# A decoder on 8 cores: softmax normalisation moved from the probabilities to the product with v

## The chip, the cores and the metric

The kernel runs on all 8 cores of one Trainium2 chip. Each core has five engines with a queue of instructions each: TensorE (PE in the rows; its weight loads are PEld), VectorE (DVE), ScalarE (ACT), GpSimd (POOL) and SyncE (SP), which here starts the transfers from HBM. The engines meet at semaphores only. The metric is the time of the slowest core in device microseconds, the median of the runs shown. The cores never wait for each other.

## The reference, cut to what matters

Two decoder layers on a batch of 4 sequences of 512 tokens with 512 features. The change lies in the first attention of the first layer, and nowhere else:

```
q = q * cos + rotate_half(q) * sin              # 16 heads of 32
k = k * cos + rotate_half(k) * sin
scores = einsum('bhqd,bhkd->bhqk', q, k) * scale
scores = where(causal, -inf, scores)
attn = softmax(scores, axis=-1)
out = einsum('bhqk,bhkd->bhqd', attn, v)
x = layernorm(x + out.transpose(0, 2, 1, 3).reshape(batch, seq_len, emb) @ Wout.T)
```

After it come a mixing attention with a context, a gated feed-forward with 4-bit weights, a linear attention, a selective scan and a second feed-forward, each with a layer norm.

## The kernel before, in words

Two cores share one sequence; each computes the whole first attention of its sequence (4 tiles of 128 query tokens, called 0 to 3, all 16 heads). Everything stays in SBUF. The order of all instructions is written out by hand; no planner sets it. PSUM has 8 banks of 128 x 512 numbers, and `first_plan` lists which product goes to which bank, in the order of use: whoever writes a bank next waits until its reader has released it (`wait_free`), and readers wait until it is full (`wait_full`).

The attention runs over **units**. A unit is one query tile and one pair of heads; there are 32 (`UNIT`, line 188). Units 0 to 15 alternate between tile 2 (even units) and tile 1 (odd units), units 16 to 31 between tile 3 and tile 0. The mask is causal, so tile t looks at t + 1 key tiles. Tiles 2 and 3 are *long* units (each head has its own PSUM bank), tiles 1 and 0 *short* (both heads share a bank). The last units of tiles 2, 1, 3, 0 are units 14, 15, 30, 31; tiles have *places* 0, 1, 2, 3 in that order.

All engines walk through the same **steps**; in step n

- TensorE makes the scores of unit n (`scores`, lines 407 and 408: product and mask), later turns the probabilities of an older unit so that keys lie on partitions (`turn_probabilities`, line 419, 128x128 transposes), and multiplies those of a still older unit with v (`weighted_values`, line 439: 128x32 weights, 128 columns, into 32 partitions of bank 6 or 7). In short units the second head's scores come behind the product with v.
- VectorE takes the negative row maxima (`maxima`, lines 666 and 671), the reciprocal of the row sums of the unit before (line 685), copies some turned probabilities (line 676), and does one of the three stages of unpacking a piece of the feed-forward's 4-bit weights (lines 810, 814, 817), 11 pieces in steps 1 to 35.
- ScalarE takes the exponentials with their row sums (`exponentials`, line 559) and copies the other turned probabilities (lines 568, 572).
- GpSimd multiplies the probabilities of the unit before by the reciprocals (line 751), and `turn_probabilities` waits for that.

When a tile's last unit u is through the product with v, ScalarE copies the result (`r_ah`, line 583), VectorE takes the rounding remainder (`r_al`, line 691) and thereby releases the PSUM bank; TensorE waits for this release before it starts the product with v of the tile that follows in that bank (units 16 and 17). In step u + 7 TensorE projects with the output weights (`project`, lines 109 to 111, 12 matmuls), VectorE adds the residual (line 697) and takes the norm's moments; in step u + 9 the norm is written (line 149). Before the change the distances are TURN = 3, WEIGH = 5, PROJECT = 7, WRITE = 9. In step 36 (FIRST_INPUT) TensorE starts on the input product of the scan (`scan_input`, line 923), whose remaining parts come after the last projection, and after them line 166 turns the normed tokens, for which the norm must be written.

Of the kernel before, what the change touches and what calls it, by code (L numbers as in the profile page):

```python
# [7 lines left out]
F32 = mybir.dt.float32  # L8
# [13 lines left out]
P = 128  # L22
# [5 lines left out]
H = 16  # L28
# [161 lines left out]

TURN, WEIGH, PROJECT, WRITE = 3, 5, 7, 9
STEPS = UNITS + WRITE + 1
# [42 lines left out]
def first_plan(k):  # L235
# [5 lines left out]
    for step in range(STEPS):  # L241
        if step < UNITS:
            order += [(("S", step, j), (j if is_long(step) else 2)) for j in range(2)]
        if ended(step - PROJECT):
            tile, place = ended(step - PROJECT)
            order.append((("y", tile), 2 if place % 2 else 5))
        if 0 <= step - TURN < UNITS:
            u = step - TURN
            order += [(("PT", u, j), (3 + j if is_long(u) else 5)) for j in heads_apart(u)]
# [25 lines left out]
    (k.r_xh_ok, k.r_w_hi_ok, k.r_wq_hi_ok, k.r_wq_lo_ok, k.r_wk_lo_ok, k.r_wv_lo_ok, k.r_wo_lo_ok, k.r_q_rot_ok,  # L275
     k.r_k_rot_ok, k.r_hi_ok, k.r_q_lo_ok, k.r_k_lo_ok, k.r_neg_max_ok, k.r_inv_sum_ok, k.r_p_ok, k.r_ah_ok,
     k.ident_in, k.rope_in, k.mask_in, k.m_w_in, k.m_ctx_in, k.m_neg_max_ok, k.m_inv_ok, k.m_a_ok) = k.sems(
        "r_xh_ok", "r_w_hi_ok", "r_wq_hi_ok", "r_wq_lo_ok", "r_wk_lo_ok", "r_wv_lo_ok", "r_wo_lo_ok",
        "r_q_rot_ok", "r_k_rot_ok", "r_hi_ok", "r_q_lo_ok", "r_k_lo_ok", "r_neg_max_ok", "r_inv_sum_ok",
        "r_p_ok", "r_ah_ok", "ident_in", "rope_in", "mask_in", "m_w_in", "m_ctx_in", "m_neg_max_ok",  # L280
        "m_inv_ok", "m_a_ok")
# [38 lines left out]
def first_tensor(k, pe):  # L320
# [90 lines left out]
    def turn_probabilities(u):  # L411
        qt = UNIT[u][0]
        pe.wait_ge(k.r_p_ok, u + 1)
        for j in range(2):
            tag, out = ("PT", u, j if is_long(u) else 0), head_place(k, plan, "PT", u, j)
            if j in heads_apart(u):
                plan.wait_free(pe, tag)
            for kt in range(qt + 1):
                done = nc.tensor.transpose(out[:, kt * P:(kt + 1) * P], k.r_p[:, u % 4, j, kt * P:(kt + 1) * P],  # L419
                                           k.ident[:])  # L420
            if is_long(u):
                plan.filled(done, tag)
        if not is_long(u):
            plan.filled(done, tag)

    def weighted_values(u):
# [8 lines left out]
        for kt in range(qt + 1):  # L435
            for j in range(2):
# [4 lines left out]
                                        k.r_pT[:, u % 2, j, kt * P:(kt + 1) * P], start=kt == 0, stop=kt == qt)  # L441
        plan.filled(done, ("PV", u))

    def project(qt, place):
# [17 lines left out]
    for step in range(STEPS):  # L462
# [10 lines left out]
        if step < UNITS and not is_long(step):  # L473
            scores(step, 1)
        if ended(step - PROJECT):
            project(*ended(step - PROJECT))
# [6 lines left out]
def first_scalar(k, act):  # L483
# [90 lines left out]
    for step in range(STEPS):  # L574
        if step == LAST_TURN:
            turned_heads(NT - 1)
        if step < UNITS:
            exponentials(step)
        if 0 <= step - TURN < UNITS:
            copy_turned(step - TURN)  # L580
        if ended(step - WEIGH):
            plan.wait_full(act, ("PV", step - WEIGH))
            nc.scalar.copy(k.r_ah[:, ended(step - WEIGH)[1] % 2, :], plan.psum(("PV", step - WEIGH))).then_inc(k.r_ah_ok, 1)
        if step == FIRST_INPUT:
            begin_convolution(k, act, 0)


def first_vector(k, dve):
# [89 lines left out]
    def invert_sums(u):  # L678

        qt, pair = UNIT[u]  # L680
        for j in range(2):
            plan.wait_released(dve, ("S", u, j))
        if u >= 2:
            dve.wait_ge(k.r_p_ok, u - 1)
        nc.vector.reciprocal(k.r_inv_sum[:, u % 2, :], k.r_row_sum[:, qt, 2 * pair:2 * pair + 2]).then_inc(  # L685
            k.r_inv_sum_ok, 1)

# [15 lines left out]
    for step in range(STEPS):  # L703
        if step == LAST_TURN:
            turned_heads(NT - 1)
        if step < UNITS:
            maxima(step)
        if 1 <= step <= UNITS:
            invert_sums(step - 1)
        if ended(step - WEIGH) and step >= UNITS:  # L710
            attended_low(step - WEIGH)
        if 0 <= step - TURN < UNITS and is_long(step - TURN) and UNIT[step - TURN][1] not in SCALAR_COPIES:
            copy_turned(step - TURN)
        if ended(step - PROJECT):
            add_residual(*ended(step - PROJECT))
        if ended(step - WEIGH) and step < UNITS:
            attended_low(step - WEIGH)
        if ended(step - WRITE):
# [11 lines left out]
def first_gpsimd(k, pool):  # L730
# [14 lines left out]
    for step in range(STEPS):  # L745
        if 1 <= step <= UNITS:
            u = step - 1
            cols = (UNIT[u][0] + 1) * P
            pool.wait_ge(k.r_inv_sum_ok, u + 1)
            p = k.r_p[:, u % 4, :, 0:cols]  # L750
            nc.gpsimd.tensor_tensor(p, p, k.r_inv_sum[:, u % 2, :, None].broadcast_to([P, 2, cols]),  # L751
                                    ALU.mult).then_inc(k.r_p_ok, 1)
        if ended(step - PROJECT):
            norm_rstd(k, pool, 0, ended(step - PROJECT)[1])
# [1064 lines left out]
def build(nc, d):  # L1819
    k = Kernel(nc, d)  # L1820
    with ExitStack() as ctx:
# [23 lines left out]
        k.r_row_sum = keep("r_row_sum", [P, NT, H], F32)  # L1845
        k.r_inv_sum = keep("r_inv_sum", [P, 2, 2], F32)
        k.m_bias = keep("m_bias", [P, 2], F32)
# [177 lines left out]
```

## Time and profile before

| | |
|---|---|
| median of 2 runs | 498.28 us (497.46 to 499.1) |
| profiled execution | 497.47 us, span 495.8 us on its slowest core (core 1) |
| spans of the 8 cores | 491.2 to 495.8 us |
| busy share of the span | PE 89%, PEld 59%, DVE 76%, ACT 51%, POOL 41% |
| chain of waits by engine | PE 57%, DVE 20%, issue 12%, ACT 5%, POOL 3% |
| POOL line 751 (the multiplication) | 51.1 us in 32 instructions |
| attention steps on core 1 | about 75 to 172 us of the span |

A busy share is the part of the span in which an engine had an instruction running. The chain of waits follows the last instruction back to what released it, again and again; only what lies on it sets the end. Idle time in a row (in square brackets, or behind the second bar) names what ended it.

### The profile page before, as it was taken

Reading aid. Unit: us, or ns where it says so; the run is one execution under the profiler, and the core shown is the slowest. Engines: PE = TensorE matmul, PEld = TensorE weight load, DVE = VectorE, ACT = ScalarE, POOL = GpSimd, SP = SyncE. Lnnn points to the kernel's source line nnn. Section 1 sums busy time; section 2 is a strip of 40 time slices with the busy share of each in tenths; the row PEclk is TensorE's granted clock in tenths of the full one; section 3 lists DMA queues with packets and bytes.
Section 4 is the critical chain, followed back from the end, with each engine's and each line's share of the span. In section 5 each row is a group of like instructions: output and inputs, shape, how many; then the busy total and the mean of one; then the engine's idle time right before and its main releaser. Section 6 shows DMA issues by size and latency. Waiting matters only on the chain.

```text
span 495.8 us, 7145 instructions; the slowest of 8 cores (491.2 to 495.8 us)
## 1 busy us (share of the span) xinstructions
PE 439.0 (89%) x2088; PEld 292.8 (59%) x2088; DVE 374.6 (76%) x556; ACT 254.6 (51%) x431; POOL 201.8 (41%) x154
## 2 busy tenths in 40 slices
PE   2889987998889999689999999996899677999995
PEld 2558875766667643334444444443678454999994
DVE  1568559998589788698999989996899665544643
ACT  2564445876456374849677887430325531335330
POOL 0045445886356112344364665567365461000001
PEclk9799999999888999779999999998799796999999
DMA  7900027464136407000000600000035030346301
GB/s 196 314 10 1 1 50 147 129 129 122 42 75 210 102 0 182 11 1 0 0 2 25 251 1 1 1 0 1 1 127 212 0 128 0 128 152 231 128 1 42
DMA packets 11669, 39.12 MB, mean 79 GB/s; under 512 B 2016, under 2 KB 2400, under 8 KB 10352
## 3 DMA queue, kind: packets, MB, share of 16 engines
q1 hardware_dynamic: 11632, 38.67, 26.3%
q8 instruction: 18, 0.29, 0.2%
q14 instruction: 19, 0.16, 0.1%
HBM read 38.14 MB, written 0.52 MB: 78 GB/s over the span
## 4 chain that ended last, share of the span: by engine, by line
PE 57%; DVE 20%; issue 12%; ACT 5%; POOL 3%; DMA 1%; DVEq 1%; POOLq 0%; ACTq 0%; SPq 0%
PE psum L968 15%; PE psum L109 7%; PE psum L110 7%; PE psum L111 7%; PE psum L997 3%; DVE s_state L1145 3%; PE psum L365 3%; ACT r_p L559 2%; DVE l_phi L1499 2%; PE psum L439 2%; DVE s_decay L1127 2%; PE psum L407 2%; PE psum L923 1%; DVE r_neg_max L666 1%; DVE x L149 1%
## 5 line engine op out<-in xcount | busy, mean ns | idle before, releaser
L968 PE MATMUL psum<-f_xT,f_w 128*128 128x512 f32 x176 | 80.5, 611 | 2.1 <-ACT f_xT L1095 2.1
L138 POOL TENSOR_TENSOR var_eps<-mean_var,ln_eps 128x1 f32<-128x1 f32 x20 | 9.8, 488 | 129.2 <-DVE mean_var L131 129.2
L751 POOL TENSOR_TENSOR r_p<-r_p,r_inv_sum 128x768 f32<-128x768 f32 (+3 forms) x32 | 51.1, 1610 | 27.3 <-DVE r_inv_sum L685 26.6
L968 PEld LDWEIGHTS psum<-f_xT,f_w 128*128 128x128 f32 x176 | 33.3, 194 | 43.0 <-issue 43.0
L1289 POOL TENSOR_TENSOR s_decay<-s_decay,s_u 128x1024 f32<-128x1024 f32 x16 | 34.9, 2179 | 45.6 <-DVE s_state L1145 32.0
L559 ACT ACTIVATE r_p<-psum,r_neg_max 128x384 f32<-128x384 f32 (+3 forms) x64 | 33.5, 530 | 29.4 <-DVE r_neg_max L666 17.5
L1107 ACT ACTIVATE s_decay<-s_dt,s_a 128x512 f32<-128x512 f32 x64 | 40.9, 714 | 9.2 <-DVE s_state L1145 9.1
L1297 POOL TENSOR_TENSOR s_y<-s_y,s_state 128x1024 f32<-128x1024 f32 x16 | 38.4, 2403 | 11.8 <-DVE s_state L1155 11.7
L982 PE MATMUL psum<-f_down,f_hT 128*128 128x512 f32 x88 | 39.3, 598 | 0.0
L1145 DVE TENSOR_TENSOR_SCAN s_state<-s_decay,s_state 128x1028 f32<-128x1028 f32 x16 | 37.1, 2321 | 0.7
L109 PE MATMUL psum<-w_xl,w_hi 128*128 128x256 f32 x128 | 37.1, 289 | 0.0
L110 PE MATMUL psum<-w_xh,w_lo 128*128 128x256 f32 x128 | 36.2, 283 | 0.0
L111 PE MATMUL psum<-w_xh,w_hi 128*128 128x256 f32 x128 | 36.2, 283 | 0.0
L1750 ACT CAST w_hi<-w_raw 128x3072 fp32r<-128x3072 f32 x8 | 22.0, 2763 | 23.9 <-PE psum L111 23.9
L407 PE MATMUL psum<-r_ks,r_qs 128*128 128x384 f32 (+3 forms) x64 | 24.6, 408 | 6.6 <-ACT r_p L559 2.4
L982 PEld LDWEIGHTS psum<-f_down,f_hT 128*128 128x128 f32 x88 | 16.3, 190 | 19.9 <-issue 19.9
L439 PE MATMUL psum<-r_pT,r_v 128*32 128x128 f32 x320 | 24.6, 285 | 3.8 <-ACT r_pT L568 2.0
L109 PE MATMUL psum<-r_w_lo,r_xh 128*128 128x512 f32 x48 | 20.6, 428 | 6.9 <-DVE r_w_lo L596 4.8
L1127 DVE SCALAR_TENSOR_TENSOR s_decay<-s_decay,psum 128x256 f32<-128x256 f32 x64 | 23.1, 417 | 3.6 <-POOL s_decay L1289 3.5
L419 PE MATMUL psum<-ident,r_p 128*128 128x128 f32 x160 | 24.5, 286 | 0.8 <-POOL r_p L751 0.8
L109 PEld LDWEIGHTS psum<-w_xl,w_hi 128*128 128x128 f32 x128 | 24.7, 193 | 0.8 <-issue 0.5
L110 PEld LDWEIGHTS psum<-w_xh,w_lo 128*128 128x128 f32 x128 | 24.6, 192 | 0.7 <-issue 0.5
(202 smaller groups left out, 1096.0 us busy)
## 6 DMA issues: line engine op xcount, KB each, us to landing
w_raw<-in_w_chunks SPq DMA_DIRECT2D x8, 1536.0 KB, 6.6
f_words<-in_f_words SPq DMA_DIRECT2D x17, 512.0 KB, 5.2
f_scales<-in_f_scales SPq DMA_DIRECT2D x17, 256.0 KB, 5.1
r_raw<-in_wqkv SPq DMA_DIRECT2D x3, 1024.0 KB, 13.2
l_raw<-in_l_w SPq DMA_DIRECT2D x4, 768.0 KB, 9.2
x<-in_x SPq DMA_DIRECT2D x4, 256.0 KB, 4.7
r_raw_o<-in_wout SPq DMA_DIRECT2D x1, 1024.0 KB, 14.4
l_wo_raw<-in_l_wo SPq DMA_DIRECT2D x1, 1024.0 KB, 4.9
```

What stands on the lines that cost most here:

```text
L109: nc.tensor.matmul(out, w_hi, x_lo, start=start, stop=False)
L110: nc.tensor.matmul(out, w_lo, x_hi, start=False, stop=False)
L111: return nc.tensor.matmul(out, w_hi, x_hi, start=False, stop=stop)
L407: nc.tensor.matmul(out, k.r_qs[:, head, q], k.r_ks[:, head, 0:cols], start=True, stop=False)
L559: plan.released(nc.scalar.activation(k.r_p[:, u % 4, j, 0:cols], head_place(k, plan, "S", u, j), ACT.Exp, bias=k.r_neg_max[:, u % 2, j:j + 1],
L751: nc.gpsimd.tensor_tensor(p, p, k.r_inv_sum[:, u % 2, :, None].broadcast_to([P, 2, cols]), ALU.mult).then_inc(k.r_p_ok, 1)
L968: done = nc.tensor.matmul(plan.psum((what, t)), k.f_w[:, col:col + P], k.f_xT[:, c, :], start=c == 0, stop=c == NE - 1)
L982: done = nc.tensor.matmul(plan.psum(("y", tt)), k.f_hT[:, t, tt * P:(tt + 1) * P], k.f_down[:, col:col + E], start=t == 0, stop=t == FT - 1)
L1107: done = nc.scalar.activation(k.s_decay[:, n % DECAYS, :, t, 1:], k.s_dt[:, t, :].rearrange("p (h l) -> p h l", h=2), ACT.Exp, scale=k.s_a ...
L1145: k.nc.vector.tensor_tensor_scan(flat, k.s_decay[:, n % DECAYS, 1].rearrange("p t l -> p (t l)"), flat, 0.0, ALU.mult, ALU.add).then_inc(k ...
L1289: k.nc.gpsimd.tensor_tensor(before, before, k.s_u[:, :, 0:BEFORE], ALU.mult).then_inc(k.s_weighed_ok, 1)
L1297: k.nc.gpsimd.tensor_tensor(k.s_y[:], k.s_y[:], k.s_state[:, n % STATES, :, 1:], ALU.add).then_inc(k.s_added_ok, 1)
```

## The change

Probabilities are no longer multiplied by the reciprocals. They go unnormalised into the product with v, and a tile's finished product is multiplied once. Per query tile, with u its last unit:

- Step u + 1: VectorE takes one reciprocal of all 16 row sums of the tile (before: one of 2 sums per unit).
- Step u + 3 (SPREAD): TensorE makes 16 matmuls (`spread_inverses`), one per head: the head's column of reciprocals, repeated 32 times, is the weight and the identity the moving side, so that the reciprocals of 128 tokens stand in 32 partitions. They go to bank 5 (places 0, 2) or bank 2 (places 1, 3). ScalarE copies them to `summed`.
- Step u + 4: VectorE multiplies the product with v by that copy, in its PSUM bank (`scale_attended`). Step u + 5: ScalarE copies (`r_ah`), then VectorE takes the remainder.
- GpSimd's multiplication of the probabilities is gone. TURN goes from 3 to 2 and WEIGH from 5 to 4, so a long unit's transposes and product now fall in a step with long scores. PROJECT and WRITE stay; FIRST_INPUT comes a step earlier.

```diff
-TURN, WEIGH, PROJECT, WRITE = 3, 5, 7, 9
+TURN, SPREAD, WEIGH, SCALE, PROJECT, WRITE = 2, 3, 4, 5, 7, 9
@@ first_plan
+        if ended(step - SPREAD):
+            tile, place = ended(step - SPREAD)
+            order.append((("inv", tile), 2 if place % 2 else 5))
@@ turn_probabilities
-        pe.wait_ge(k.r_p_ok, u + 1)
         for j in range(2):
             tag, out = ("PT", u, j if is_long(u) else 0), head_place(k, plan, "PT", u, j)
+            plan.wait_released(pe, ("S", u, j))
@@ TensorE
+    def spread_inverses(qt, place):
+        pe.wait_ge(k.r_inv_sum_ok, place + 1)
+        plan.wait_free(pe, ("inv", qt))
+        for head in range(H):
+            f, row = head // HPT, head % HPT * HD
+            done = nc.tensor.matmul(plan.psum(("inv", qt))[row:row + HD, f * P:(f + 1) * P],
+                                    k.r_inv_sum[:, place % 2, head:head + 1].broadcast_to([P, HD]), k.ident[:],
+                                    start=True, stop=True)
+        plan.filled(done, ("inv", qt))
@@ TensorE, in a step, between the short second scores and project
+        if ended(step - SPREAD):
+            spread_inverses(*ended(step - SPREAD))
@@ ScalarE, in a step, between exponentials and copy_turned
+        if ended(step - SPREAD):
+            qt, place = ended(step - SPREAD)
+            plan.wait_full(act, ("inv", qt))
+            norm_wait_slot(k, act, 0, place)
+            plan.released(nc.scalar.copy(k.summed[:, place % 2, :], plan.psum(("inv", qt))), ("inv", qt))
...
-        if ended(step - WEIGH):
-            plan.wait_full(act, ("PV", step - WEIGH))
+        if ended(step - SCALE):
+            qt, place = ended(step - SCALE)
+            act.wait_ge(k.r_scaled_ok, place + 1)
@@ VectorE
+    def scale_attended(u):
+        qt, place = ended(u)
+        plan.wait_released(dve, ("inv", qt))
+        plan.wait_full(dve, ("PV", u))
+        nc.vector.tensor_tensor(plan.psum(("PV", u)), plan.psum(("PV", u)), k.summed[:, place % 2, :],
+                                ALU.mult).then_inc(k.r_scaled_ok, 1)
...
-        if 1 <= step <= UNITS:
+        if ended(step - 1):
             invert_sums(step - 1)
-        if ended(step - WEIGH) and step >= UNITS:
-            attended_low(step - WEIGH)
+        if ended(step - WEIGH):
+            scale_attended(step - WEIGH)
@@ GpSimd, in a step
-        if 1 <= step <= UNITS:
-            u = step - 1
-            cols = (UNIT[u][0] + 1) * P
-            pool.wait_ge(k.r_inv_sum_ok, u + 1)
-            p = k.r_p[:, u % 4, :, 0:cols]
-            nc.gpsimd.tensor_tensor(p, p, k.r_inv_sum[:, u % 2, :, None].broadcast_to([P, 2, cols]),
-                                    ALU.mult).then_inc(k.r_p_ok, 1)
```

**TensorE in step 17** (rows: line, operation, output <- inputs, shape, repeats). Before: scores of unit 17, product with v of unit 12, second scores, transposes of unit 14, scores of unit 18:

```order
L407 MATMUL psum<-r_ks,r_qs 128x128
L408 MATMUL psum<-mask_b,ident_b 128x128
L439 MATMUL psum<-r_pT,r_v 32x128 x6
L407 MATMUL psum<-r_ks,r_qs 128x128
L408 MATMUL psum<-mask_b,ident_b 128x128
L419 MATMUL psum<-ident,r_p 128x128 x6
L407 MATMUL psum<-r_ks,r_qs 128x512
```

With the change, the same step; the 16 small matmuls stand ahead of the transposes of unit 15, which go to the same bank 5:

```order
L410 MATMUL psum<-r_ks,r_qs 128x128
L411 MATMUL psum<-mask_b,ident_b 128x128
L442 MATMUL psum<-r_pT,r_v 32x128 x4
L410 MATMUL psum<-r_ks,r_qs 128x128
L411 MATMUL psum<-mask_b,ident_b 128x128
L453 MATMUL psum<-ident,r_inv_sum 32x128 x16
L422 MATMUL psum<-ident,r_p 128x128 x4
L410 MATMUL psum<-r_ks,r_qs 128x512
```

The short unit's transposes and product now stand in the short step, and the small matmuls come between them and the scores.

**TensorE in steps 20 and 21.** Before (the third row group is the product of unit 15, the last one that uses bank 7 for tile 1; the x8 is unit 16's, the first that needs bank 6 released):

```order
L407 MATMUL psum<-r_ks,r_qs 128x512
L408 MATMUL psum<-mask_b,ident_b 128x128
L439 MATMUL psum<-r_pT,r_v 32x128 x4
L419 MATMUL psum<-ident,r_p 128x128 x2
L407 MATMUL psum<-r_ks,r_qs 128x128
L408 MATMUL psum<-mask_b,ident_b 128x128
L439 MATMUL psum<-r_pT,r_v 32x128 x8
L407 MATMUL psum<-r_ks,r_qs 128x128
L408 MATMUL psum<-mask_b,ident_b 128x128
L109 MATMUL psum<-r_wo_lo,r_ah 128x512
```

With the change:

```order
L410 MATMUL psum<-r_ks,r_qs 128x512
L411 MATMUL psum<-mask_b,ident_b 128x128
L442 MATMUL psum<-r_pT,r_v 32x128 x8
L422 MATMUL psum<-ident,r_p 128x128 x8
L410 MATMUL psum<-r_ks,r_qs 128x128
L411 MATMUL psum<-mask_b,ident_b 128x128
L442 MATMUL psum<-r_pT,r_v 32x128 x2
L410 MATMUL psum<-r_ks,r_qs 128x128
L411 MATMUL psum<-mask_b,ident_b 128x128
L109 MATMUL psum<-r_wo_lo,r_ah 128x512
```

Unit 16's product with v moved from step 21 to step 20, and unit 17's (x2) from behind the projection, in step 22, to ahead of it.

**VectorE in steps 18 to 20.** Before (L671 is the maxima of step 19, L691 the remainders of places 0 and 1):

```order
L666 TENSOR_REDUCE r_neg_max<-psum 128x1 x2
L685 RECIPROCAL r_inv_sum<-r_row_sum 128x2
L817 SCALAR_TENSOR_TENSOR f_w<-f_words,f_scales 128x1024
L671 TENSOR_REDUCE r_neg_max<-psum 128x2
L685 RECIPROCAL r_inv_sum<-r_row_sum 128x2
L676 COPY r_pT<-psum 128x512
L691 TENSOR_TENSOR r_al<-psum,r_ah 128x512
L810 TENSOR_SCALAR f_words<-f_words,f_shift 128x1024
L666 TENSOR_REDUCE r_neg_max<-psum 128x1 x2
L685 RECIPROCAL r_inv_sum<-r_row_sum 128x2
L691 TENSOR_TENSOR r_al<-psum,r_ah 128x512
```

With the change (L711 is the multiplication in PSUM, L717 the remainder):

```order
L688 TENSOR_REDUCE r_neg_max<-psum 128x1 x2
L711 TENSOR_TENSOR psum<-psum,summed 128x512
L698 COPY r_pT<-psum 128x512
L836 SCALAR_TENSOR_TENSOR f_w<-f_words,f_scales 128x1024
L693 TENSOR_REDUCE r_neg_max<-psum 128x2
L711 TENSOR_TENSOR psum<-psum,summed 128x512
L717 TENSOR_TENSOR r_al<-psum,r_ah 128x512
L829 TENSOR_SCALAR f_words<-f_words,f_shift 128x1024
L688 TENSOR_REDUCE r_neg_max<-psum 128x1 x2
L717 TENSOR_TENSOR r_al<-psum,r_ah 128x512
```

Both remainders stay in steps 19 and 20, each with a multiplication one step ahead of it, while the products that wait for them come a step earlier.

## Rows read from the trace of the kernel before

**Rows 1.** Busy time by stretch: us, PE, PEld, DVE, ACT, POOL (count), PEclk, DMA.

```profile
82.40:113.00 30.60, 28.16 (x261) 20.88 (x260) 29.76 (x55) 22.24 (x72) 23.85 (x14) 1.00 0.47 112
113.00:132.90 19.90, 16.00 (x115) 12.05 (x116) 14.13 (x28) 11.16 (x34) 10.55 (x7) 0.91 0.33 80
132.90:159.10 26.20, 22.99 (x190) 17.38 (x189) 23.12 (x42) 14.63 (x47) 14.90 (x13) 0.87 0.51 139
```

**Rows 2.** VectorE's unpacking: durations ns min/median/max; then 82.4 to 113 us, busy us, mean ns.

```profile
L810 DVE TENSOR_SCALAR f_words<-f_words,f_shift x17: 679/754/2080, 77.8 to 260.5; 128x1024 int32<-128x1024 int32 x16, 128x512 int32<-128x512 int32 x1
L817 DVE SCALAR_TENSOR_TENSOR f_w<-f_words,f_scales x11: 1199/1481/2319, 85.1 to 162.7; 128x1024 f32<-128x1024 f16 x11
...
L817 DVE SCALAR_TENSOR_TENSOR f_w<-f_words,f_scales 128x1024 f32<-128x1024 f16 x5 | 7.6, 1521 | 0.0
L814 DVE TENSOR_SCALAR f_words<-f_words 128x1024 int32<-128x1024 int32 x5 | 4.9, 986 | 0.0
L810 DVE TENSOR_SCALAR f_words<-f_words,f_shift 128x1024 int32<-128x1024 int32 x4 | 4.5, 1128 | 0.0
```

**Rows 3.** VectorE in order of time: start us, us.

```profile
82.39 1.01 DVE L666 TENSOR_REDUCE r_neg_max<-psum 128x1 f32<-128x384 f32 x2
...
99.50 0.15 DVE L685 RECIPROCAL r_inv_sum<-r_row_sum 128x2 f32<-128x2 f32 x1
99.57 0.95 DVE L810 TENSOR_SCALAR f_words<-f_words,f_shift 128x1024 int32<-128x1024 int32 x1
...
113.00 1.27 DVE L666 TENSOR_REDUCE r_neg_max<-psum 128x1 f32<-128x512 f32 x2
...
138.67 1.77 DVE L149 TENSOR_SCALAR x<-summed,mean_var,rstd 128x512 f32<-128x512 f32 x1
140.35 0.68 DVE L814 TENSOR_SCALAR f_words<-f_words 128x1024 int32<-128x1024 int32 x1
140.96 1.28 DVE L666 TENSOR_REDUCE r_neg_max<-psum 128x1 f32<-128x512 f32 x2
...
142.23 0.52 DVE L149 TENSOR_SCALAR x<-summed,mean_var,rstd 128x512 f32<-128x512 f32 x1
...
158.70 0.41 DVE L671 TENSOR_REDUCE r_neg_max<-psum 128x2 f32<-128x256 f32 x1
```

**Rows 4.** TensorE through one pair of steps in units 0 to 15.

```profile
91.88 0.82 PE L419 MATMUL psum<-ident,r_p 128*128 128x128 f32 x6
...
95.59 0.82 PE L419 MATMUL psum<-ident,r_p 128*128 128x128 f32 x6
```

**Rows 5.** TensorE around the change of tiles, and the releases it waits for.

```profile
121.58 0.69 DVE L691 TENSOR_TENSOR r_al<-psum,r_ah 128x512 fp32r<-128x512 f32 x1 [1.31 <-ACT r_ah L583]
122.62 1.07 PE L439 MATMUL psum<-r_pT,r_v 128*32 128x128 f32 x16 [1.39 <-DVE r_al L691]
...
125.22 0.60 ACT L583 CAST r_ah<-psum 128x512 fp32r<-128x512 f32 x1
125.48 0.77 PE L109 MATMUL psum<-r_wo_lo,r_ah 128*128 128x512 f32 x1 [1.46 <-ACT r_pT L572]
...
128.61 0.39 PE L110 MATMUL psum<-r_wo_hi,r_al 128*128 128x512 f32 x1
```

**Rows 6.** TensorE later, in order of time.

```profile
135.82 0.30 PE L407 MATMUL psum<-r_ks,r_qs 128*128 128x128 f32 x1 [0.79 <-DVE summed L697]
...
136.12 1.07 PE L439 MATMUL psum<-r_pT,r_v 128*32 128x128 f32 x16
...
146.65 1.92 PE L439 MATMUL psum<-r_pT,r_v 128*32 128x128 f32 x16 [0.39 <-ACT r_pT L568]
```

**Rows 7.** The drain: GpSimd, TensorE, in order of time.

```profile
161.98 1.05 POOL L751 TENSOR_TENSOR r_p<-r_p,r_inv_sum 128x256 f32<-128x256 f32 x1 [0.77 <-DVE r_inv_sum L685]
...
163.63 1.29 PE L439 MATMUL psum<-r_pT,r_v 128*32 128x128 f32 x20
...
171.90 0.39 PE L111 MATMUL psum<-r_wo_hi,r_ah 128*128 128x512 f32 x1
```

More of the change, by code:

```diff
@@ L275, in first_plan @@
     (k.r_xh_ok, k.r_w_hi_ok, k.r_wq_hi_ok, k.r_wq_lo_ok, k.r_wk_lo_ok, k.r_wv_lo_ok, k.r_wo_lo_ok, k.r_q_rot_ok,
-     k.r_k_rot_ok, k.r_hi_ok, k.r_q_lo_ok, k.r_k_lo_ok, k.r_neg_max_ok, k.r_inv_sum_ok, k.r_p_ok, k.r_ah_ok,
+     k.r_k_rot_ok, k.r_hi_ok, k.r_q_lo_ok, k.r_k_lo_ok, k.r_neg_max_ok, k.r_inv_sum_ok, k.r_scaled_ok, k.r_ah_ok,
      k.ident_in, k.rope_in, k.mask_in, k.m_w_in, k.m_ctx_in, k.m_neg_max_ok, k.m_inv_ok, k.m_a_ok) = k.sems(
@@ L279, in first_plan @@
         "r_q_rot_ok", "r_k_rot_ok", "r_hi_ok", "r_q_lo_ok", "r_k_lo_ok", "r_neg_max_ok", "r_inv_sum_ok",
-        "r_p_ok", "r_ah_ok", "ident_in", "rope_in", "mask_in", "m_w_in", "m_ctx_in", "m_neg_max_ok",
+        "r_scaled_ok", "r_ah_ok", "ident_in", "rope_in", "mask_in", "m_w_in", "m_ctx_in", "m_neg_max_ok",
         "m_inv_ok", "m_a_ok")
@@ L578, in first_scalar @@
             exponentials(step)
+        if ended(step - SPREAD):
[3 more added lines that the diff above has]
+            plan.released(nc.scalar.copy(k.summed[:, place % 2, :], plan.psum(("inv", qt))), ("inv", qt))
         if 0 <= step - TURN < UNITS:
             copy_turned(step - TURN)
-        if ended(step - WEIGH):
-            plan.wait_full(act, ("PV", step - WEIGH))
-            nc.scalar.copy(k.r_ah[:, ended(step - WEIGH)[1] % 2, :], plan.psum(("PV", step - WEIGH))).then_inc(k.r_ah_ok, 1)
+        if ended(step - SCALE):
+            qt, place = ended(step - SCALE)
+            act.wait_ge(k.r_scaled_ok, place + 1)
+            nc.scalar.copy(k.r_ah[:, place % 2, :], plan.psum(("PV", step - SCALE))).then_inc(k.r_ah_ok, 1)
         if step == FIRST_INPUT:
@@ L678, in invert_sums @@
     def invert_sums(u):
-        qt, pair = UNIT[u]
+        qt, place = ended(u)
         for j in range(2):
             plan.wait_released(dve, ("S", u, j))
[L683 to L686, printed above, removed]
+        nc.vector.reciprocal(k.r_inv_sum[:, place % 2, :], k.r_row_sum[:, qt, :]).then_inc(k.r_inv_sum_ok, 1)
+    def scale_attended(u):
+        qt, place = ended(u)
+        plan.wait_released(dve, ("inv", qt))
+        plan.wait_full(dve, ("PV", u))
+        nc.vector.tensor_tensor(plan.psum(("PV", u)), plan.psum(("PV", u)), k.summed[:, place % 2, :],
+                                ALU.mult).then_inc(k.r_scaled_ok, 1)
     def attended_low(u):
@@ L715, in first_vector @@
             add_residual(*ended(step - PROJECT))
-        if ended(step - WEIGH) and step < UNITS:
-            attended_low(step - WEIGH)
+        if ended(step - SCALE):
+            attended_low(step - SCALE)
         if ended(step - WRITE):
@@ L1845, in build @@
         k.r_row_sum = keep("r_row_sum", [P, NT, H], F32)
-        k.r_inv_sum = keep("r_inv_sum", [P, 2, 2], F32)
+        k.r_inv_sum = keep("r_inv_sum", [P, 2, H], F32)
         k.m_bias = keep("m_bias", [P, 2], F32)
```

## The prediction

> **What bounds the kernel now.** I read the page first: TensorE has work in 89% of the span and carries 57% of the chain of waits. The change touches only the attention steps, so I then read the busy times by stretch [rows 1]. Up to 113 us VectorE is full (29.76 of 30.60 us) and TensorE nearly (28.16). From 113 to 132.9 us neither is: 16.00 and 14.13 of 19.90, with the granted clock down to 0.91, so waits set the pace. From 132.9 to 159.1 us both have gaps again (22.99 and 23.12 of 26.20). After it TensorE works on to the last projection's matmul at 171.90 us [rows 7]. Behind it TensorE runs straight into the scan's input product, so what the attention gains or loses shifts everything after it by as much.
>
> Where does VectorE's time go? Its unpacking lines vary threefold at equal shapes: line 810 takes 679 to 2080 ns, line 817 1199 to 2319 [rows 2]; the norm's write takes 1.77 us once and 0.52 us once [rows 3]. GpSimd's 31 multiplications run beside the long ones. Reductions out of PSUM show nothing of the kind (1.27 and 1.28 us). So a multiplication on GpSimd holds up VectorE's SBUF work, and the change takes it away.
>
> **The change, part by part.** I cut the stage at three of VectorE's maxima: steps 16, 24 and 31, at 113.00, 140.96 and 158.70 us [rows 3].
>
> *GpSimd's multiplications go.* They cost TensorE hardly a wait of their own; their price is VectorE's stretch. Up to 113 us lines 810, 814 and 817 were busy 4.5, 4.9 and 7.6 us in 4, 5 and 5 instructions, where 0.68, 0.68 and 1.20 us each would do [rows 2, 3]: 4.9 us of stretch. By the same reckoning about 6.3 us follow after it, 1.25 of them in the one norm write. Reciprocals cost 0.07 us of VectorE each, start to start [rows 3]: 28 fewer, 2.0 us.
>
> *First part, steps 2 to 16.* Before: 82.39 to 113.00 us, 7 pairs of steps at 4.37 us. VectorE falls to (30.6 - 4.9 - 14 x 0.07) / 7 = 3.5 us a pair. TensorE then is late next: from one x6 transpose group to the next it ran a whole pair without a wait in 95.59 - 91.88 = 3.71 us [rows 4], and moving TURN and WEIGH changes the order, not this sum. With a few waits I take 3.8 us, so 7 x 0.57 = **-4.0 us** (bounds: 3.71 gives -4.6, and -1.5 if waits return).
>
> *Change of tiles, steps 16 to 24.* Before 27.96 us. What is added, all on TensorE's path:
>
> - Two groups of 16 small matmuls. No row shows this operation. Nearest are the products with v, of equal shape (128x32 weights, 128 columns): x20 rows took 1.29 us and x16 1.07 [rows 7, 6]; a row counts each matmul twice, so one costs (1.29 - 1.07) / 2 = 0.11 us, and 16 cost 1.8. Bounds: none at all if they fill idle time, and twice as much at the lower clock, since an x16 group took 1.92 us there against 1.07 [rows 6]. I take 2 x 1.8 = 3.6 us, as TensorE is the late engine on entering.
> - The transposes of unit 15 need bank 5, which ScalarE empties only after the small matmuls: about 0.25 us to the copy, 0.60 for it by its nearest row, `r_ah` [rows 5], 0.2 back: 1.05 us. For place 1 the transposes of unit 16 hide it but for 0.25. Together 1.3 us. Behind that copy on ScalarE stands the copy of turned probabilities, which is due later.
> - Units 16 and 17 wait for the remainders. Before, TensorE stood 1.39 us ahead of unit 16's product and 1.46 ahead of the projection [rows 5]. Both products now come a step earlier, the remainders do not. From the second scores of step 19 the chain is maxima 0.4, exponentials 0.8, short copy 0.3, `r_ah` 0.6, remainder 0.7, with 0.7 between engines: 3.5 us, against 1.0 us of work in front of unit 16: 2.5 us idle. Unit 17 then waits for VectorE's unpacking 0.7 and maxima 1.3, exponentials' tail and two copies on ScalarE 1.7, `r_ah`, remainder and hand-overs 1.7: 5.0 us after the first release, with 2.0 of work in TensorE: 3.0 us. That is 5.5 against 2.85: +2.65.
> - In step 21 unit 19's transposes now want bank 5 right after the projection, so they wait for the residual on VectorE, 1.2 us; in step 23 a wait of 0.79 us of the same kind [rows 6] grows by 0.7, because VectorE first copies unit 20's transposes.
>
> Sum +9.45. Off go the stretched norm write (1.25), other stretch in front of step 24 (0.8), and half of what the low clock cost: seven projection matmuls took 128.61 - 125.48 = 3.1 us [rows 5] where those at full clock took 0.235 each, 1.5 us more, after two idle times in TensorE. Longer idle times make a fall likely again, hence half. **+6.6 us** (bounds: +3 with the small matmuls in idle time, +9.5 with nothing off).
>
> *Steps 24 to 31.* Before: 140.96 to 159.11 us, 18.15 us. VectorE's own work unstretched is 13.6 (four long maxima at 1.2 and four short at 0.34, three stages at 1.14 and four at 0.6, two copies at 0.6, a norm write at 0.45); TensorE's low clock from 145.7 us cost some 3 us, by 0.85 for each x16 product [rows 6]. I take 15.3, **-2.85 us** (bounds -4.5 and 0).
>
> *Drain.* Before 159.11 to 172.1 us, 13.0. It gains the wait for GpSimd's last result and the 2.08 us unpacking ahead of it, about 2.05 us [rows 2, 7], and pays two small-matmul groups (3.6) and one bank-5 wait (1.05): **+2.6 us** (bounds +0.5 and +6). VectorE's four multiplications in PSUM cost about 0.69 each by the remainder's row [rows 5]; they lie inside these chains.
>
> Sum: -4.0 + 6.6 - 2.85 + 2.6 = +2.35. The profiled execution took 497.47 us (span 495.8 and 1.7 around it), giving 499.8; it lay 0.8 below the median, so the median comes to **500.6 us**. After the attention nothing changes.
>
> **The Trainium skill against a row.** The small matmuls were priced at 0.11 us with no overlap: products with v alternate between two groups of 32 columns and still take that each [rows 7]. The Trainium skill ("TensorE: Matmul & The Clock Gate", "Part 3: Packing small matmuls — row/col tiling") has tiles of the array working at once, 2.38 times faster for three column tiles of 32. By it, as an estimate, 16 would cost 0.75 us instead of 1.8, and the sum would be 4.2 us lower.
>
> **Rivals.**
>
> 1. *VectorE's relief carries through* (faster). All stretch, 11.2 us, was on the path, and the small matmuls fill TensorE's idle time of 3.9 us in 113 to 132.9 us [rows 1]. Terms -4.6, +3, -4.5, +0.5: -5.6, **492.7 us**. For it: VectorE is full in the first part. Against: TensorE is nearly as full, and the idle time there is waiting for the very releases that don't come earlier.
> 2. *Long meets long* (slower). With TURN and WEIGH even, a long step gives TensorE 2.5 us of work and a short one 0.9, while ScalarE's two long copies (0.5 each) stand between long exponentials and the product that TensorE wants at once. If this leaves TensorE waiting 0.5 us a pair in 11 pairs, the time is 5.5 over the forecast, **506.1 us**. It decides from the point where a pair takes over 4.1 us in units 0 to 15. For it: waits on line 568 exist already, 0.39 us in one row [rows 6]. Against: the work in between is the same.
> 3. *Column groups overlap.* The 16 matmuls address four column groups in turn, the product with v only two. If that lets two run at a time, 16 cost 0.9 us instead of 1.8, and four times that saves 3.6: **497.0 us**. Against: two groups in turn show no overlap [rows 7]. The skill's rule above is this rival's.
>
> **How the numbers follow.** Forecast 0.45, rival 1 0.2, rival 2 0.2, rival 3 0.1; 0.05 for something unseen. The forecast alone, by its bounds with half of each, spans 497 to 504. The range for 8 in 10 reaches to rivals 1 and 2 and lies at 492.5 to 507. A measurement of this kernel tells from no change about 2%, 10 us: faster needs 488.3, beyond rival 1's sum, 0.05; slower needs 508.2, rival 2 with the low clock back, 0.09; within 0.86.
>
> **What would show it.** Right: lines 810, 814 and 817 all at their minima; step 16's maxima near 109 us; TensorE idle over 2 us ahead of the products of units 16 and 17; small-matmul groups of 1.8 us; the last projection at about 174 us. Wrong: pairs of over 4.1 us in the first part (rival 2), groups under 1 us (rival 3), or TensorE not waiting at the change of tiles (rival 1). The low clock is the weakest term: a fall of it elsewhere moves the sum by up to 3 us.

## The result: a little slower, as forecast

The changed kernel takes 502.53 us (median of 11 runs, 500.87 to 523.8), the kernel before 499.06 us (median of 10) beside it: a ratio of 1.0073, 95% interval 1.0054 to 1.0092, or 3.6 us more. The forecast was 500.6 us, with a range of 492.5 to 507. The profiled execution took 501.67 us with a span of 500.1 us on its slowest core, core 4 (cores 495.7 to 500.1); before it was 497.47 us. In some executions a part of the cores runs at a lower granted clock throughout and takes some per cent longer; the four runs of experiments 9 and 10 are of that kind, so no ratio is drawn from them and only their cores at full pace are read.

The page of the changed kernel, engine busy times:

```profile
PE 437.8 (88%) x2216; PEld 295.1 (59%) x2216; DVE 363.8 (73%) x532; ACT 256.1 (51%) x435; POOL 150.5 (30%) x122
```

GpSimd loses 51 us, VectorE 10.8 us, and TensorE's busy time does not grow (439.0 before, over another core's span). Yet the kernel is slower: busy time that an engine loses is no gain where it would have waited. Rows below are those of a run's slowest core, unless another is named.

The stretches of the changed kernel on core 4, cut at the same places as the prediction did (maxima of steps 16, 24 and 31, last residual); columns: us, PE, PEld, DVE, ACT, POOL busy (instructions), PEclk, DMA share, GB/s:

```profile
83.28:109.58 26.30, 25.67 (x255) 19.86 (x255) 24.59 (x41) 22.00 (x73) 0.00 (x0) 1.00 0.57 134
109.58:144.48 34.90, 27.03 (x253) 20.79 (x247) 20.01 (x35) 15.65 (x47) 2.48 (x4) 0.90 0.31 69
144.48:159.54 15.06, 14.34 (x150) 11.19 (x148) 14.10 (x24) 11.97 (x38) 0.00 (x0) 1.00 0.60 163
159.54:178.57 19.03, 15.38 (x133) 10.96 (x130) 11.05 (x19) 5.81 (x14) 0.74 (x2) 0.91 0.45 104
```

In the first stretch TensorE is full (25.67 of 26.30), where before VectorE was [rows 1]. In the second and the fourth nobody is: that is where the time went.

The same cuts for the kernels before and after and for experiments 1 to 5 and 8, each the median over the cores of its profiled execution, worked out from VectorE's rows (us). The sum adds the medians; the last column is what follows the last residual, and the time ahead of step 2 is in neither:

| kernel | steps 2 to 16 | 16 to 20 | 20 to 24 | 24 to 31 | drain, to the last residual | sum | after it |
|---|---|---|---|---|---|---|---|
| before | 30.59 | 9.84 | 16.61 | 17.61 | 14.62 | 89.3 | 321.0 |
| changed | 26.30 | 13.11 | 21.66 | 15.07 | 19.00 | 95.1 | 319.9 |
| convolution later | 26.30 | 13.12 | 20.84 | 15.06 | 15.56 | 90.9 | 320.7 |
| early release | 26.31 | 13.15 | 17.72 | 15.06 | 17.48 | 89.7 | 320.7 |
| before, no multiplication | 27.57 | 9.25 | 15.39 | 15.23 | 14.93 | 82.4 | 320.2 |
| old distances | 27.51 | 11.78 | 21.64 | 15.41 | 21.35 | 97.7 | 318.6 |
| both edits | 26.29 | 13.15 | 17.73 | 15.06 | 15.57 | 87.8 | 320.1 |
| small matmuls in the long step | 26.29 | 12.90 | 16.52 | 15.06 | 17.25 | 88.0 | 318.6 |

Most columns agree between the 8 cores within 0.1 us. 20 to 24 and the drain spread by up to 1.6 us in one kernel, and in the kernel before also 24 to 31 (17.1 us on four cores, 18.1 on the other four), as the granted clock fell there for longer on some cores than on others: in the changed kernel's drain it stayed full on cores 0 and 6, which took 17.5 us, and fell on the other six, which took 18.9 to 19.0. The last column spreads by 1.7 to 4.2 us between the cores of one kernel.

VectorE's unpacking in the changed kernel, durations in ns, minimum, median and maximum, the answer to [rows 2]:

```profile
L829 DVE TENSOR_SCALAR f_words<-f_words,f_shift x17: 658/745/948, 79.8 to 264.7; 128x1024 int32<-128x1024 int32 x16, 128x512 int32<-128x512 int32 x1
L836 DVE SCALAR_TENSOR_TENSOR f_w<-f_words,f_scales x11: 1159/1215/1226, 85.9 to 161.4; 128x1024 f32<-128x1024 f16 x11
```

The maxima fell from 2080 to 948 ns and from 2319 to 1226 ns. Experiment 3, which leaves out only the multiplication, shows the same (947 and 1227 ns), so the stretch was GpSimd's, and it is gone. This agrees with the Trainium skill ("SBUF — State Buffer", "Who interferes with whom"), by which VectorE and GpSimd share a pair of SBUF ports, used by VectorE in its two-port modes and for a second input in SBUF, and the one that comes second waits for the other's whole instruction.

TensorE at the change of tiles, in order of time: start, us, line, operation, count, idle time before it and what ended it. This answers to [rows 5]:

```profile
111.67 1.08 PE L453 MATMUL psum<-ident,r_inv_sum 128*32 128x128 f32 x32
113.87 0.63 PE L422 MATMUL psum<-ident,r_p 128*128 128x128 f32 x4 [1.12 <-ACT summed L599]
...
122.47 1.79 PE L442 MATMUL psum<-r_pT,r_v 128*32 128x128 f32 x16 [2.56 <-DVE r_al L717]
124.19 1.97 PE L422 MATMUL psum<-ident,r_p 128*128 128x128 f32 x8
...
128.37 0.41 PE L442 MATMUL psum<-r_pT,r_v 128*32 128x128 f32 x4 [2.07 <-DVE r_al L717]
...
134.52 0.43 PE L422 MATMUL psum<-ident,r_p 128*128 128x128 f32 x2 [1.01 <-DVE summed L723]
...
141.59 0.30 PE L410 MATMUL psum<-r_ks,r_qs 128*128 128x128 f32 x1 [1.10 <-DVE summed L723]
```

Five of the waits that the prediction placed are there, under the names it gave: 1.12 us for the copy out of bank 5, 2.56 and 2.07 for the remainders, 1.01 and 1.10 for the residuals; only the 0.25 us for place 1's copy shows no row. Behind the 2.56 us the clock falls: the product of unit 16 takes 1.79 us instead of 1.07. What was not foreseen is in the first row: 16 small matmuls (32 records) take 1.08 us and not 1.8.

The drain of the changed kernel, VectorE and then TensorE, same columns:

```profile
166.87 0.68 DVE L717 TENSOR_TENSOR r_al<-psum,r_ah 128x512 fp32r<-128x512 f32 x1
...
169.69 2.47 DVE L964 SCALAR_TENSOR_TENSOR s_conv<-s_xi,s_small,s_conv 128x512 f32<-128x512 f32 x3 [1.52 <-ACT s_xi L956]
172.08 0.68 DVE L717 TENSOR_TENSOR r_al<-psum,r_ah 128x512 fp32r<-128x512 f32 x1
```

```profile
173.12 0.47 PE L109 MATMUL psum<-r_wo_lo,r_ah 128*128 128x512 f32 x1 [2.25 <-DVE r_al L717]
...
174.36 0.63 PE L110 MATMUL psum<-r_wo_hi,r_al 128*128 128x512 f32 x1
```

Between the two remainders now stands the scan's first convolution, 1.52 us of waiting and 2.47 us of work. The last projection waits for the second remainder, 2.25 us, and then runs at the lower clock for the most part. Before, both remainders came ahead of the convolution:

```profile
165.48 0.69 DVE L691 TENSOR_TENSOR r_al<-psum,r_ah 128x512 fp32r<-128x512 f32 x1 [0.70 <-ACT r_ah L583]
...
166.69 0.69 DVE L691 TENSOR_TENSOR r_al<-psum,r_ah 128x512 fp32r<-128x512 f32 x1
...
168.92 2.48 DVE L945 SCALAR_TENSOR_TENSOR s_conv<-s_xi,s_small,s_conv 128x512 f32<-128x512 f32 x3 [1.52 <-ACT s_xi L937]
```

This was the miss.

### The profile page after: what moved, and what is told of

Its sections match the earlier page's. It is cut to its first block, busy times and chain, and to the rows that moved or that the text cites. A ratio compares the mean times of both kernels' runs of the same rounds, so it can differ in the third digit from the quotient of the medians.

```text
span 500.1 us, 7287 instructions; the slowest of 8 cores (495.7 to 500.1 us)
## 1 busy us (share of the span) xinstructions
PE 437.8 (88%) x2216; PEld 295.1 (59%) x2216; DVE 363.8 (73%) x532; ACT 256.1 (51%) x435; POOL 150.5 (30%) x122
## 3 DMA queue, kind: packets, MB, share of 16 engines
q1 hardware_dynamic: 11632, 38.67, 26.6%
## 4 chain that ended last, share of the span: by engine, by line
PE 59%; DVE 18%; issue 11%; ACT 4%; POOL 3%; DMA 2%; DVEq 1%; SPq 0%; POOLq 0%; ACTq 0%
PE psum L987 16%; PE psum L109 7%; PE psum L111 7%; PE psum L110 7%; PE psum L442 3%; PE psum L422 3%; DVE s_state L1164 3%; PE psum L1016 2%; DVE l_phi L1518 2%; PE psum L410 2%; PE psum L368 2%; DMA f_scales<-in_f_scales 2%; DVE x L149 1%; DVE s_decay L1146 1%; DVE moments L129 1%
## 5 line engine op out<-in xcount | busy, mean ns | idle before, releaser
L1308 POOL TENSOR_TENSOR s_decay<-s_decay,s_u 128x1024 f32<-128x1024 f32 x16 | 34.9, 2181 | 45.5 <-DVE s_state L1164 32.0
L109 PE MATMUL psum<-r_w_lo,r_xh 128*128 128x512 f32 x48 | 20.9, 435 | 7.0 <-DVE r_w_lo L618 4.7
L111 PEld LDWEIGHTS psum<-w_xh,w_hi 128*128 128x128 f32 x128 | 24.6, 192 | 0.0
```

The source lines that it names most:

```text
L109: nc.tensor.matmul(out, w_hi, x_lo, start=start, stop=False)
L111: return nc.tensor.matmul(out, w_hi, x_hi, start=False, stop=stop)
L1308: k.nc.gpsimd.tensor_tensor(before, before, k.s_u[:, :, 0:BEFORE], ALU.mult).then_inc(k.s_weighed_ok, 1)
```

## The experiments

**1. The convolution one step later.** On ScalarE and VectorE only:

```diff
+FIRST_CONVOLVED = FIRST_INPUT + 1
@@ first_scalar, first_vector
-        if step == FIRST_INPUT:
+        if step == FIRST_CONVOLVED:
```

> The changed kernel with the scan's first convolution one step later on ScalarE and VectorE (step 36, behind the last tile's remainder), TensorE's order untouched. Theory: in the changed kernel the last projection waited for a remainder that stood behind the convolution on VectorE (2.25 us idle, and low clock after it), so the drain from the last maxima to the last residual falls from a median of 19.0 us to about 15, and the time by 3.5 to 4.5 us against the changed kernel, to a ratio of about 0.999 to 1.001 against the kernel before. Rival: the small matmuls and the bank-5 wait make the drain long; then it stays over 18 us and the ratio stays at 1.007.

Measured: ratio 1.0048 (1.0028 to 1.0067), 500.88 us. The drain falls from 19.00 to 15.56 us on the median core. On VectorE the two remainders stand together again:

```profile
168.38 0.68 DVE L718 TENSOR_TENSOR r_al<-psum,r_ah 128x512 fp32r<-128x512 f32 x1
168.98 0.68 DVE L834 TENSOR_SCALAR f_words<-f_words 128x1024 int32<-128x1024 int32 x1
169.58 0.68 DVE L718 TENSOR_TENSOR r_al<-psum,r_ah 128x512 fp32r<-128x512 f32 x1
...
171.80 2.47 DVE L965 SCALAR_TENSOR_TENSOR s_conv<-s_xi,s_small,s_conv 128x512 f32<-128x512 f32 x3 [1.52 <-ACT s_xi L957]
```

The cause stands: the wait was for the remainder behind the convolution, and the place of the convolution in the order was worth 3.4 us of the drain. The rival (small matmuls and bank 5) is left with the 0.9 us by which the drain still exceeds that of the kernel before. The time missed its range, though: 1.2 us gained by the two ratios instead of 3.5 to 4.5, and their intervals overlap. 0.8 us is given back behind the attention (last column of the table); the rest is not accounted for.

**2. Early release.** The scaled product goes to SBUF and frees its bank at once:

```diff
-        nc.vector.tensor_tensor(plan.psum(("PV", u)), plan.psum(("PV", u)), k.summed[:, place % 2, :],
-                                ALU.mult).then_inc(k.r_scaled_ok, 1)
+        plan.released(nc.vector.tensor_tensor(k.summed[:, place % 2, :], plan.psum(("PV", u)), k.summed[:, place % 2, :],
+                                              ALU.mult), ("PV", u), PAIRS)
```

with `r_ah` and `r_al` taken from `k.summed`. The projection, which had waited for the bank's release, now waits for `r_al` by `r_scaled_ok`.

> The changed kernel, but the scaled product goes to SBUF (over the copy of the reciprocals) and releases its PSUM bank with that instruction; rounding high and low parts are taken from SBUF. Theory: the waits of TensorE ahead of units 16 and 17 (2.56 and 2.07 us) are waits for the remainder's release, so they go, the stretch from step 16 to 24 falls from a median of 34.8 us to 28 to 30, and the time by 4 to 6 us, ratio 0.995 to 0.999. Rival: the copy of turned probabilities or the exponentials are as late, then the same idle time stands under ScalarE's name and the stretch stays at 33 us or more.

Measured: ratio 0.9986 (0.9963 to 1.0009), 498.53 us. The ratio is as expected. Steps 16 to 24 take 30.9 us instead of 34.8, a little above the expected 28 to 30. TensorE's waits from 78 to 180 us, the longest first (us in total, times, longest):

```profile
PE psum L422 <- DVE summed L723: 3.3, 1, 3.3
PE psum L109 <- DVE r_al L717: 2.7, 2, 2.2
PE psum L422 <- ACT summed L599: 2.0, 2, 1.1
PE psum L410 <- DVE summed L723: 1.1, 1, 1.1
```

No wait for `r_al` ahead of a product with v is left, so these were waits for the release, as the theory said. Some of it came back at the next obstacle: unit 19's transposes wait 3.3 us for the residual that empties bank 5, where they had waited 1.0.

**3. The kernel before without the multiplication.** GpSimd's instruction left out, old distances; nothing is normalised.

> The kernel before with only GpSimd's multiplication of the probabilities left out (no normalisation anywhere, distances TURN 3 and WEIGH 5 kept, reciprocals still taken). Theory: the multiplication's price is VectorE's stretch; steps 2 to 16 fall from 30.6 to 26 to 27 us, steps 24 to 31 by 2 to 3, the drain by 1 to 2, and the time by 7 to 10 us, ratio 0.980 to 0.986. Rival: TensorE is as late as VectorE everywhere, and what is gained up to step 16 is waited for later; then the ratio is 0.99 or more.

Measured: ratio 0.9856 (0.9804 to 0.9908), 492.32 us. This is what the removal alone is worth: 3.0 us in steps 2 to 16, 0.6, 1.2 and 2.4 in the next parts, and nothing in the drain, where 1 to 2 had been expected. The drain is not shorter; ahead of the last transposes TensorE had hardly waited for GpSimd. In the kernel before:

```profile
163.29 0.41 PE L419 MATMUL psum<-ident,r_p 128*128 128x128 f32 x2 [0.22 <-POOL r_p L751]
```

**4. Old distances.** The change with TURN 3 and WEIGH 5, so that the scaling comes a step later; the first convolution is set to step 37:

```diff
-TURN, SPREAD, WEIGH, SCALE, PROJECT, WRITE = 2, 3, 4, 5, 7, 9
+TURN, SPREAD, WEIGH, SCALE, PROJECT, WRITE = 3, 3, 5, 6, 7, 9
```

> The changed kernel with the distances of before (TURN 3, WEIGH 5), SPREAD 3, the scaling one step later (step u + 5, high part and remainder in u + 6), and the first convolution in step 37. Theory: shorter distances gave nothing in steps 2 to 16 (TensorE is bound by its work), so these stay at 26 to 27 us; bank 5 is no longer wanted in the step of the small matmuls, and unit 16's product gets no more distance from the remainder than in the changed kernel, so steps 16 to 24 take 31 to 34 us; the drain 16 to 18. Ratio 0.998 to 1.004. Rival (long meets long): the new distances cost by themselves; then steps 2 to 16 fall below 26 and steps 24 to 31 below 14.5.

Measured: ratio 1.0142 (1.0093 to 1.0191), 505.52 us, outside the expected range. TensorE at the change of tiles:

```profile
115.19 1.08 PE L454 MATMUL psum<-ident,r_inv_sum 128*32 128x128 f32 x32 [1.53 <-ACT r_pT L589]
...
128.25 1.68 PE L443 MATMUL psum<-r_pT,r_v 128*32 128x128 f32 x16 [3.81 <-DVE r_al L718]
```

With the scaling later, the remainder is later and unit 16 waits 3.81 us. The small matmuls wait for bank 5 themselves (1.53 us), so the conflict there moved and did not go. Steps 16 to 24 are within the range (33.4 us), the drain is far outside it: 21.35 us where 16 to 18 had been expected. There the last remainder stands on VectorE behind a residual that itself waits 3.5 us for its projection; no further run takes this apart. Two points: steps 2 to 16 take 27.5 us as in experiment 3, so the shorter distances give 1.2 us, which the theory had denied. And in the stretches without a change of tiles they cost nothing: rival 2 of the prediction, long meets long, is refuted by the changed kernel's 26.3 and 15.1 us, where it asked for 0.5 us more in each pair. At the change of tiles they do cost (experiment 10).

**5. Both edits.** Experiments 1 and 2 together.

> The changed kernel with both edits of the first two experiments: scaled product to SBUF with early release, first convolution a step later. Theory: the two losses are independent (change of tiles, drain), so steps 20 to 24 take 17.7 us and the drain 14 to 14.5, below the 14.62 of the kernel before; ratio 0.993 to 0.996, the first version that beats the kernel before. Rival: what the drain gains is given back behind the attention, as part of it was in the first experiment; then the ratio stays at 0.998.

Measured: ratio 0.9937 (0.9913 to 0.9960), 495.43 us, faster than the kernel before by 3 us. The columns of the table are those of the two single edits, to 0.1 us, so the two losses are independent. The drain is 15.57 us as in experiment 1 and not the 14 to 14.5 expected: it stays above the 14.62 of the kernel before. The rival (all given back, 0.998) lies outside the interval.

**6 and 7. The order of the small matmuls.** Heads by column group, four of one group in succession, and alternating between two groups:

```diff
-        for head in range(H):
+        for head in [4 * f + r for r in range(HPT) for f in range(NE)]:                                      # 6
+        for head in [4 * f + 2 * half + r for half in range(2) for f in range(NE) for r in range(2)]:        # 7
```

> The changed kernel with the 16 small matmuls in another order: four heads of one 32-column group in succession, then the next group. Theory: the group costs 1.0 us and not 1.8 because four column groups taken in turn overlap; in this order it costs 1.8 us or more. Rival: it is cheap because nothing accumulates and the moving side is always the identity; then it stays at about 1.0 us.

> The changed kernel with the 16 small matmuls in an order that alternates between two column groups, as the product with v does. Theory of overlap: about 1.8 us for 16, 0.11 each, as in the product with v. Rival: about 1.0 us, as with four groups.

The first group of 16 (start, us, line) with one column group at a time, and below it from the other kernel with two:

```profile
112.88 2.46 PE L453 MATMUL psum<-ident,r_inv_sum 128*32 128x128 f32 x32
```

```profile
113.92 1.54 PE L453 MATMUL psum<-ident,r_inv_sum 128*32 128x128 f32 x32
```

Against 1.08 us with four groups in turn. All 8 cores of the three kernels show these three durations. The same 16 matmuls with the same operands cost 2.46, 1.54 or 1.08 us by nothing but their order, so it is shown that work on different column groups overlaps, and the rival (no accumulation, one moving side) falls. Whether the matmuls themselves overlap, or one group's weight load and another's matmul, these rows do not separate. One execution each took 507.34 and 501.02 us; the first has 2.1 us more in steps 16 to 20 and 2.3 in the drain than the changed kernel. With two groups, 1.54 us lies between the 1.8 of the theory and the 1.0 of its rival: 0.10 us for a matmul, near the 0.11 by which the prediction had priced it from the product with v.

**8. All small matmuls in the long step.** Both edits, and places 0 and 2 spread a step later (steps 18 and 34), the multiplication last in its step:

```diff
+def spreading(step):
+    found = [ended(step - SPREAD), ended(step - SPREAD - 1)]
+    return [at for late, at in enumerate(found) if at and at[1] % 2 == 1 - late]
```

> The kernel with both edits, and the small matmuls of places 0 and 2 one step later, beside those of places 1 and 3 (steps 18 and 34), where no transposes want bank 5; the scaling stands at the end of its step on VectorE. Theory: the waits of 1.12 and 0.90 us ahead of the transposes in bank 5 go, steps 16 to 20 fall from 13.1 to about 12, the drain by another 0.5 to 1, ratio 0.990 to 0.994. Rival: the two copies on ScalarE stand one behind the other, and the short scores of step 19, in bank 2, wait instead; then steps 16 to 20 stay at 13 us and the ratio is that of the version with both edits.

Measured: ratio 0.9929 (0.9905 to 0.9953), 494.80 us. TensorE:

```profile
114.46 1.95 PE L459 MATMUL psum<-ident,r_inv_sum 128*32 128x128 f32 x64
116.35 1.09 PE L428 MATMUL psum<-ident,r_p 128*128 128x128 f32 x8
...
119.98 1.07 PE L448 MATMUL psum<-r_pT,r_v 128*32 128x128 f32 x16 [0.63 <-DVE summed L716]
```

Both groups run together in 1.95 us and nothing waits for bank 5 behind them. Steps 16 to 20 fall by only 0.25 us (12 expected), steps 20 to 24 by 1.2; the drain grows by 1.7 us. Both parts of the edit show in VectorE's rows there:

```profile
161.73 0.69 DVE L716 TENSOR_TENSOR summed<-psum,summed 128x512 f32<-128x512 f32 x1 [1.82 <-ACT summed L604]
...
163.84 0.69 DVE L838 TENSOR_SCALAR f_words<-f_words 128x1024 int32<-128x1024 int32 x1
164.44 0.68 DVE L716 TENSOR_TENSOR summed<-psum,summed 128x512 f32<-128x512 f32 x1
```

The first scaling waits 1.82 us for the second of the two copies, which now stand one behind the other. The second scaling, now last in its step, starts 2.9 us after that copy, and its remainder, the convolution and the residuals follow it. How much each part costs was not tried. Up to step 24 a gain, in the drain a loss; the ratios of experiments 5 and 8 do not differ beyond their intervals.

**9. Only place 0 later.** The long step for place 0, the drain as in experiment 5 (`at[1] == 0` in place of the parity).

> The kernel with both edits, and only place 0's small matmuls a step later (step 18, beside place 1's); the drain as in the version with both edits. Theory: the last experiment's gains up to step 24 (12.9 and 16.5 us) and the shorter drain (15.6) are independent and add up: about 86.4 us from step 2 to the last residual, 1.5 us less than either, ratio 0.988 to 0.992. Rival: what follows the attention gives part of it back (it has taken between 318.6 and 321 us); then the ratio stays at 0.993.

518.12 us, with 511.02 us for the kernel before beside it. Cores 0, 1, 4 and 5 show 26.3, 12.9, 16.1 to 17.6, 15.1 and 15.6 us, the columns expected. The same kernel again, and the version of experiment 5 beside it:

> The kernel of the run before last once more, since the chip was disturbed then: undisturbed cores showed 26.3, 12.9, 16.1 to 17.7, 15.1 and 15.6 us from step 2 to the last residual, as expected. Theory: ratio 0.988 to 0.992 against the kernel before. Rival: 0.993, as the version with both edits, what follows giving the rest back.

> The version with both edits once more, on the same chip as the kernel above: ratio 0.992 to 0.996, and 1 to 2 us above it.

Medians of 519.78 and 515.98 us against 517.01 for the kernel before, from executions that lie between 497.7 and 526.6 us, say nothing about 1 us. Whether this version beats experiments 5 and 8 as a whole stays open.

**10. Nothing scaled.** The changed kernel without small matmuls, copies and multiplications in PSUM:

> The changed kernel without small matmuls, copies and multiplications in PSUM (the reciprocals are taken and not used, nothing is normalised), all distances as in the changed kernel. Theory: the change of tiles got longer mainly because the products of units 16 and 17 came a step nearer to the remainders; the waits stay, so steps 20 to 24 take 19 us or more against 16.6 before, and only steps 16 to 20 fall, to 9 or 10 us; the drain keeps the wait behind the convolution, 16 to 17.5 us. Rival: the small matmuls and their copies made it late; then steps 20 to 24 fall to 15.4 us as in the kernel without the multiplication.

512.61 us, with 511.02 us for the kernel before beside it. Cores 2 to 5 show 26.3 to 26.6, 9.9, 20.9 (22.3 on core 5), 15.1 and 15.8 us (16.8 on core 5). TensorE's longest waits from 78 to 185 us on core 2:

```profile
PE psum L439 <- DVE r_al L707: 5.4, 2, 2.7
PE psum L109 <- DVE r_al L707: 2.2, 1, 2.2
```

With no scaling at all, steps 20 to 24 still take 20.9 us against 16.6 before, and the products still wait 5.4 us for the remainders. Experiment 3, which scales nothing either but has the old distances, takes 15.4 us there. The theory holds: what lengthened these steps was the new distance, and the new work added little. In steps 16 to 20 it is the work: 13.1 us with it, 9.9 without. The drain came out slightly under the expected 16 to 17.5 on three of the four cores.

## Why the prediction was right, and where it was not

Both profiled executions are read on their slowest cores, as the prediction was: the sum up to the last residual grew from 91.3 us (core 1) to 95.3 us (core 4), +3.9, where +2.35 was forecast. Core 1 was one of two cores before that took 18.1 us from step 20 to 24, where the others took 16.6; on the median core the attention grew by 5.8 us. That the time still came within 2 us of the forecast is in part luck: terms that missed in opposite directions, a base that was slow itself, and 1 us less behind the attention.

- **Steps 2 to 16**: -4.0 forecast, 30.6 to 26.3 us, -4.3. The relief is 3.0 of it (experiment 3). The rest is the shorter distances (experiments 3 and 4), which the prediction had put at nothing with "this order, not this sum": the work is the same, but fewer waits stand in it. Two errors of a microsecond in opposite directions: it expected 3.8 us a pair from the relief alone, which gives 3.94; with the shorter distances as well it is 3.76.
- **Steps 16 to 24**: +6.6 on 27.96 gives 34.6; measured 34.9 on core 4. On the slowest cores right as a sum, with terms that missed; on the median core the stretch grew by 8.3 us, from 26.5 to 34.8. The small matmuls were priced at 1.8 us for 16 and took 1.08: rival 3 was right about its mechanism (1.1 and not 1.8, 0.9 in its own sum), and it had a chance of 0.1 only. This took off 1.4 us at 1.08 us a group. The two waits for remainders were 2.56 and 2.07, not 2.5 and 3.0. Against this the low clock, of which the prediction had taken off half, came back in full: on core 4 unit 16's product took 0.7 us more, its transposes 0.9, and eight of the first projection's twelve matmuls took 0.60 to 0.63 us instead of 0.39. Cores 0 and 3, where unit 16's product kept its 1.07 us and five or six of the projection's matmuls were that slow, took 1 us less in steps 20 to 24.
- **Steps 24 to 31**: 15.3 us forecast, 15.06 measured on core 4.
- **Drain**: +2.6 forecast, 14.62 to 19.03 us, +4.4. This is the step that failed. With the convolution behind both remainders it is +0.9 (experiment 1); the convolution made it 3.4 us more. That FIRST_INPUT comes a step earlier was known, but the sum has no term for the instructions that it issues on VectorE, in front of the last remainder. The other terms missed too, in opposite directions: the 2.05 us gained from GpSimd's last result and the long unpacking were nothing by themselves (experiment 3: 14.93 us against 14.62), the first group took 1.08 us and not 1.8, and the wait for bank 5 was 0.90 us and not 1.05.
- **After the attention nothing changes**: what follows it took 321.0 us on the median core before and 319.9 after, and between 318.6 and 321.0 over the versions, in no order that follows the length of the attention. From the first instruction that writes `s_decay`, in the scan, the median core still took 274.8 us before and 272.7 after. But the cores of one execution differ there by up to 3 us (272.6 to 275.3 before, 272.5 to 275.5 after). What decides this was not tried and stays open.
- **Rival 1** (the relief carries through) failed for the reason given: the two stretches with idle time wait for releases. With the releases mended (experiments 5 and 8) the relief does carry, to 3.0 and 3.6 us under the kernel before. Experiment 3, where nothing is normalised, lies 6 to 7 us under it.

## What to carry to other kernels

Whoever takes work off an engine should ask which release comes later or earlier by it: here a relief worth 6 to 7 us was eaten by two bank releases, one misplaced group of instructions and the new work itself, and two edits of a few lines turned +3.6 into -3 us. When a distance in a pipeline is shortened, every constant derived from it moves too: list the instructions it issues on each engine and look at what they now stand in front of. Where another product waits for a PSUM bank, let the first instruction of the chain that reads it carry the values to SBUF and release it, instead of the last: this was worth 3.9 us in steps 16 to 24 here.

## What the runs showed of the hardware

Sixteen matmuls with 32 columns of weights and 128 moving columns cost 2.46 us with one column group in succession, 1.54 us alternating between two and 1.08 us with all four in turn, at the full granted clock: a factor of 2.3 by order alone. This agrees with the Trainium skill ("TensorE: Matmul & The Clock Gate", "Part 3: Packing small matmuls — row/col tiling"), by which tiles of the array work at once, as far as the rows go: they show that the groups overlap, and not which part of the work does. The prediction had taken the price at two groups from the product with v and concluded that nothing overlapped. With one group in succession the price of these matmuls is 0.15 us, so the products with v, at 0.11 us, probably overlapped too; no run tried them in another order.
